# Label rows among the products: all ten of a chunk on VectorE

## The diff under test

For the 50 chunks in `LABEL_X`, VectorE does all ten rows instead of seven; GpSimd and ScalarE do none and only pass on their semaphores. Chunks 50 to 79 keep three or four rows on GpSimd and ScalarE. One wait of TensorE is added, on `s_y` before the first transpose of `z` in a block after the first.

```diff
 def pool_rows(c):
-    return 3 if c < MORE or c % 2 else 4
+    return 0 if c in LABEL_X else 3 + (1 - c % 2)
...
                 pool.wait_ge(s_lab[n], 16 * turn)
+                if c in LABEL_X:
+                    pool.nop().then_inc(s_lp, 1)
+                    continue
                 for k in range(LK - pool_rows(c), LK):
                     sl = labels(c)[:, k * E:(k + 1) * E]
                     ins = pool.tensor_tensor(sl, sl, o8[:, t % 2, :], ALU.mult)
...
                 act.wait_ge(s_lp, c + 1)
+                if c in LABEL_X:
+                    act.nop().then_inc(s_la, 1)
+                    return
                 for k in range(LK - pool_rows(c), LK):
...
                     if t and c == 0:
                         pe.wait_ge(s_zT, 2 * t)
+                        pe.wait_ge(s_y, t)
```

## The computation

```python
# e: (512, 50, 300) gathered embeddings; label_embedding: (512, 200, 300)
h = concat([q1, q2], axis=1) @ w5 + b5            # (512, 300), q1, q2 attention pools of e
cross = h[:, iu] * h[:, ju] * g                   # (512, 44850), all pairs i < j of 300
f7 = cross @ w7 + b7                              # 44850 x 300 weights
out8 = concat([h @ w6 + b6, f7], axis=1) @ w8 + b8    # (512, 300)
z = einsum('bu,bku->bk', out8, label_embedding)   # (512, 200)
y = relu(relu(concat([z, dense_ctx]) @ W_top1 + b_top1) @ W_top2 + b_top2) @ W_top3
```

## Baseline

| | us |
|---|---|
| median of 3 runs | 1115.49 (1115.4 to 1116.85) |
| profiled execution, its own time | 1113.87 |
| profiled execution, span | 1112.1 |
| PE busy | 944.6 (85%) |
| DVE busy | 824.7 (74%) |
| POOL busy | 414.7 (37%) |
| ACT busy | 257.8 (23%) |
| DMA, mean | 308 GB/s |

### Its profile

How to read it: one execution, slowest core, us unless ns; L and a number is a source line. 1 busy time by engine, 2 the same in 40 slices (tenths; PEclk the granted TensorE clock), 3 DMA queues, 4 the chain that set the end, 5 groups by cost and what they waited for, 6 DMA issues and landing times. The chain is left out here.

```text
span 1112.1 us, 12967 instructions
## 1 busy us (share of the span) xinstructions
PE 944.6 (85%) x3730; PEld 681.6 (61%) x3730; DVE 824.7 (74%) x2964; ACT 257.8 (23%) x1013; POOL 414.7 (37%) x459
## 2 busy tenths in 40 slices
PE   0584889999999999998999999989999998895212
PEld 0253447677677777776777777667777566664212
DVE  4860898987987444449999744698888787779974
ACT  2533150423514000004221000202230031005453
POOL 7777717556520000017432000443320531113774
PEclk9788899999999999999999999999999999998555
DMA  8645988899856346997999984889899989998993
GB/s 247 227 115 161 303 296 274 304 316 320 293 173 183 128 131 230 415 394 272 412 407 414 412 336 173 266 303 392 354 384 411 374 303 406 404 406 362 427 427 151
DMA packets 102758, 342.07 MB, mean 308 GB/s; under 512 B 10787, under 2 KB 65325, under 8 KB 92446
## 3 DMA queue, kind: packets, MB, share of 16 engines
q1 hardware_dynamic: 88974, 308.45, 72.8%
q0 software_dynamic: 9600, 30.73, 9.0%
q10 hardware_dynamic: 4112, 2.06, 0.7%
HBM read 338.22 MB, written 2.98 MB: 307 GB/s over the span
## 5 line engine op out<-in xcount | busy, mean ns | idle before, releaser
L963 PE MATMUL acc<-raw,cross 125*128 125x300 f32 x2872 | 762.4, 421 | 44.9 <-DVE cross L639 33.9
L963 PEld LDWEIGHTS acc<-raw,cross 125*128 125x128 f32 x2872 | 537.6, 191 | 255.9 <-DVE cross L639 51.5
L639 DVE SCALAR_TENSOR_TENSOR cross<-first,g,second 125x128 f32<-125x128 f32 (+1 forms) x946 | 421.3, 482 | 170.2 <-PE acc L963 126.6
L548 POOL TENSOR_TENSOR stream<-stream,o 128x300 f32<-128x300 f32 x175 | 148.9, 881 | 518.5 <-DVE o L671 349.8
L536 POOL DMA_INDIRECT stream<-in_pair,idx x200 | 201.9, 1010 | 111.2 <-issue 58.2
L582 DVE SCALAR_TENSOR_TENSOR junk<-stream,wsc 128x300 f32<-128x300 f32 x400 | 168.9, 464 | 15.3 <-DMA stream<-in_pair,idx 15.3
L688 DVE CUSTOM_DVE_ANT_0 stream<-stream,xp 128x300 f32<-128x300 f32 x385 | 152.7, 459 | 8.2 <-DMA stream<-in_lab 7.9
L922 PE MATMUL xp<-stream,early 128*128 128x301 f32 x400 | 111.8, 430 | 9.4 <-DVE early L614 9.4
L824 ACT ACTIVATE stream<-stream 128x300 f32<-128x300 f32 x175 | 76.8, 441 | 112.5 <-POOL stream L548 112.5
L922 PEld LDWEIGHTS xp<-stream,early 128*128 128x128 f32 x400 | 77.8, 195 | 38.6 <-DVE early L614 11.9
L720 ACT ACTIVATE xp<-stream 128x300 f32<-128x300 f32 x200 | 84.7, 424 | 53.0 <-DMA stream<-in_pair,idx 37.9
(11 more groups left out here) (81 smaller groups left out, 333.7 us busy)
## 6 DMA issues: line engine op xcount, KB each, us to landing
raw<-in_w SPq DMA_DIRECT2D x158, 900.0 KB, 7.0
stream<-in_lab SPq DMA_DIRECT2D x56, 1500.0 KB, 10.6
second<-h_rows SPq DMA_DIRECT2D x82, 256.0 KB, 9.2
early<-in_lab SPq DMA_DIRECT2D x9, 1500.0 KB, 11.5
spare<-in_lab SPq DMA_DIRECT2D x9, 1500.0 KB, 11.2
second<-h_rows SPq DMA_DIRECT2D x76, 128.0 KB, 5.8
raw<-in_lab SPq DMA_DIRECT2D x4, 1500.0 KB, 24.6
stream<-in_pair,idx POOLq DMA_INDIRECT x200, 4.9
```

What stands on the lines that cost most here:

```text
L548: ins = pool.tensor_tensor(sl, sl, o8[:, t % 2, :], ALU.mult)
L639: dve.scalar_tensor_tensor(chunks(cross[0:TP, x % CR, 0:(hi - lo) * P]), first[0:TP, lo:hi, k, :], g[0:TP, TR * r + k:TR * r + k + 1], chu ...
L963: ins = pe.matmul(acc[:, t, 0:E], cross[0:TP, x % CR, (t - lo) * P:(t - lo + 1) * P], raw[0:TP, v % RAWS, n * E:(n + 1) * E], start=False, ...
```

## Measured

The kernel now needs 1.6% less time.

| | before | after |
|---|---|---|
| median, us | 1115.45 | 1097.15 (1094.16 to 1098.38) |
| ratio, 95% interval | | 0.9843 [0.9817, 0.9869] |
| span of the profiled execution, us | 1112.1 | 1094.5 |

The change made the kernel 18.3 us faster. 1109.5 us with a range of 1102 to 1118 had been predicted, so the direction was right and the size about a third of what came.

A forecast was written before the change was run, and what follows sets the result against it. TensorE was to stay the limit in the densest stretch, with DMA limiting it towards the end. 1115.5 us, minus 8 regained from waits for cross tiles, plus 2 lost late, gave 1109.5 us, range 1102 to 1118.

The forecast's parts named there:

- the prediction's sum: Whole kernel: 1115.5 us, minus 8 us of TensorE waits regained, plus 2 us lost again late, gives 1109.5 us.
- GpSimd's bursts: At block label releases: GpSimd works through loaded chunks in one burst, slowing VectorE's cross tiles; without them VectorE catches up.
- the 13.0 us: TensorE's idle time behind VectorE's cross tiles, in nine waits, largely at block label releases; about 8 us expected back.
- The price of a contended tile: VectorE's cross tiles: 0.73 us each beside GpSimd's multiplies, 0.43 without, so little over half speed.
- About 1 us per block release: Directly behind each block's release: three more label rows on VectorE cost about 1 us each time.
- VectorE's 6.9 us per dense chunk: Densest stretch: ten label rows and seven double tiles take VectorE 6.9 us against TensorE's 7.1, so TensorE stays the limit.
- the way to slower: Dense chunks: if cross tiles take 0.5 us with GpSimd silent, 40 chunks lose 0.3 us each, ending near 1124; slower 0.17.
- about 2 us of the gain: Towards the end: TensorE limited by DMA and the tail waiting for labels keep perhaps 2 us of the gain.

## Looking back

### Why the prediction had the direction right and the size wrong

The main cause of the measured gain: when a block's `out8` is ready, seven or eight label chunks lie loaded, and GpSimd multiplies its rows of them for some 20 us without a pause. Meanwhile each cross tile on VectorE takes about as long as one multiply of GpSimd, 0.83 us instead of 0.30 (single) or 0.92 instead of 0.41 (double). TensorE needs a single tile each 0.51 us and a double one each 1.01 (six steps in 3.03 and 6.06 us). Single tiles alone fall below that pace; double ones do with the label rows between them, 7 x 0.92 + 7 x 0.39 = 9.2 us where TensorE needs 7.1. So TensorE runs at VectorE's pace. With the multiplies gone, the stretches after the three releases are 2.9, 5.9 and 7.6 us shorter; with 72 unused products put back on GpSimd in just these stretches, whose results nobody reads, the kernel takes 1116.08 us again instead of 1097.15. In the terms of the prediction's sum the two traces give 16.4 us back, 2.5 us lost where DMA is the limit and 1.1 us gained after it, against 8 back and 2 lost.

- That GpSimd's bursts slow the cross tiles and that their end is the gain: right. The prediction gave ScalarE no part in it, without saying why, and that was right too: with GpSimd's multiplies alone left out, and ScalarE summing the rows as loaded, the kernel took 1097.39 us.
- That the bursts cost at most the 13.0 us for which TensorE's matmuls waited for cross tiles, of which 8 would come back: this step failed. Against the kernel that leaves out the multiplies and keeps seven rows on VectorE, the three stretches were some 20 us too long (28.7, 31.8 and 30.4 against 24.6, 24.8 and 21.6), and 16.4 us of it came back where 8 had been put down. The list of matmul waits holds 11.3 us of that, since it misses tiles that each come only a little late, and TensorE counts as busy meanwhile. In 881 to 889 us of the kernel before, TensorE counts as busy 7.54 of 8 us, with 21 matmul records, where 31 or 32 fit at two for each 0.51 us:

```profile
881.00:889.00 8.00, 7.54 (x21) 2.96 (x21) 8.00 (x11) 0.28 (x1) 8.00 (x11) 1.00 0.83 298
```

  The weight loads do show it, 2.96 us of 8. At full pace they are busy about three quarters of the time, 22.64 of 30 us in the 870 to 900 us window of after. The weight loads' own list of waits shows it as well: 25.1 us in the three stretches before, 5.7 after. (The Trainium skill says in "Perfetto Trace Analysis", section "Identifying the Most-Contended Engine", that the busy share of matmuls is a poor measure of how close TensorE is to its limit, and that the busy share of the weight loads, beside the arithmetic done per time, is to be read instead. This row agrees.) The sign stood ahead of the prediction: in the 870 to 900 us window of before the weight loads are busy 14.04 of 30 us.
- The price of a contended tile was taken as 0.73 against 0.43 us, "a little over half speed". The row it came from is most likely a mixture: five tiles took 3.65 us, but GpSimd's three multiplies ended 2.6 us after the first tile began, and three tiles at 0.92 with two at 0.43 make 3.6. In a burst every tile pays, 0.92 against 0.41. For single tiles it is 0.83 against 0.30, nearly three times, since the tile still goes with one multiply. The third burst falls on single steps and was the dearest, 7.6 us.
- About 1 us per block release for the three more rows directly behind it: right. The stretches of the changed kernel are 25.8, 25.9 and 22.8 us, against 24.6, 24.8 and 21.6 with seven rows and no multiplies.
- That VectorE's 6.9 us per dense chunk just fit into 7.1: right. Between the bursts the steps take the same time as before to 0.1 us (186.2 and 186.1; 132.5 in both), and cross tiles take 0.41 us, not the 0.5 of the way to slower.
- That about 2 us of the gain is lost where DMA is the limit and in the tail: the number came near, steps 766 to 922 took 92.8 us instead of 90.3, but by luck for the greater part. With the multiplies only spread or left out, and seven rows on VectorE, a lead of 20 us over the kernel before arrives there, and the stretch takes just 0.8 and 1.3 us more. With ten rows and the 72 unused products no lead arrives, and the stretch takes 92.5 us all the same. What costs most of it must be VectorE's ten rows in one piece. They take 3.9 us, and eight single tiles in reserve last TensorE 4.0; six steps around a chunk then take up to 4.4 us instead of 3.03, and TensorE waits 7.1 us for cross tiles there, where it waited 1.8. The prediction priced this behind the block releases only. In the tail, after step 922, the changed kernel lost nothing; it gained 1.1 us.

Why the label rows are spared and the cross tiles are not: the label row stays at 0.39 us beside GpSimd (rows start at 504.50 and 504.88 us in the middle of the first burst of the kernel before). (The Trainium skill, "SBUF — State Buffer", section "Who interferes with whom", has a rule for it: a VectorE instruction with two inputs in SBUF contends with a GpSimd instruction that reads SBUF, one with at most one SBUF input, outside the two-port modes, does not. It fits: the cross tile reads `first` and `second` from SBUF, the label row one operand from SBUF and `o8p` from PSUM. No run here moved an operand, so the rule itself is not tested.)

Open: with the multiplies kept and only spread the median was 3.2 us above the change, and the two intervals overlap, so the difference may be none. Its trace is 5.2 us ahead of the changed kernel's from step 282 to 922 and loses 7.1 us after that. There GpSimd is held by the added wait for 12.1 us and then has 15 multiplies to work off:

```profile
983.86 12.25 POOL L550 TENSOR_TENSOR stream<-stream,o 128x300 f32<-128x300 f32 x15 [12.08 <-DVE cross L641]
```

That this makes the end longer is likely and not tested. Not settled either is how much of the gain of that kernel comes from the spreading and how much from the label rows beside which GpSimd then runs. The added wait on `s_y` and the fourth row of three chunks were not run alone.

### What to carry to other kernels

A supplier that is a little late at every tile hardly shows in the matmuls' waits. Compare counts of matmul records, the busy time and the waits of the weight loads, or the start times of the loads that a step sets free, window by window, between a stretch with the suspected neighbour and one without. And don't compare totals of waits over the whole kernel: here 13.0 and 11.9 us looked alike, while 7.1 us went from one place and 5.3 came in another.

Before moving GpSimd's work to another engine, look at when it runs. A few microseconds beside the wrong instruction were hidden by a queue of eight tiles; twenty without a pause were not. One wait, which both spread GpSimd's work and put it beside VectorE's label rows, gained 14 us (1114.67 to 1100.35 us) with no work moved.

### What the runs showed of the hardware that had not been expected

Beside GpSimd's back-to-back multiplies VectorE's two-operand product goes at their pace, about one for one: 0.83 us for 128 columns (GpSimd's multiply 0.83) and 0.92 us for 256 columns (GpSimd's 0.93 to 0.98), where alone they take 0.30 and 0.41. So the narrow tile pays the larger factor. That the price follows the length of GpSimd's instruction fits these numbers, but no run varied that length by itself. GpSimd's 128x300 multiply takes 0.79 us beside label rows (three in 2.38 us). Products of GpSimd on only 64 partitions, in buffers that VectorE was not using, held VectorE back nearly as much (0.86 us for a double tile).
